# Eight-core state-space layer: early rows of B and C by broadcast loads instead of GpSimd broadcasts, first output tile's additions moved to GpSimd

**Profiler page.** One profiled execution on the slowest core, in us unless ns is written; L12 is line 12 of the kernel. 1 busy time (PEld: TensorE's weight loads), 2 busy tenths in 40 slices (PEclk: granted clock), 3 DMA queues, 4 the chain that ended last, 5 costly groups with the idle time before them and its releaser, 6 DMA issues. The chain is left out here.

```text
span 721.6 us, 8363 instructions; the slowest of 8 cores (713.3 to 721.6 us)
## 1 busy us (share of the span) xinstructions
PE 600.0 (83%) x2234; PEld 330.8 (46%) x2234; DVE 611.9 (85%) x1190; ACT 416.3 (58%) x1008; POOL 415.5 (58%) x201
## 2 busy tenths in 40 slices
PE   3999989999655777687588898898888779997997
PEld 2634444478533444344344444454354445453543
DVE  5999998348816999999999999999999999986522
ACT  2740104224326887877878878788788887751110
POOL 1180000000728989879879989989898998822000
PEclk9999999999956898988989999999999999998799
DMA  8312323147216007100100110200102300008101
GB/s 250 103 58 79 96 51 97 59 121 219 72 35 143 31 0 233 34 0 31 33 0 31 31 60 30 91 19 14 31 20 86 104 30 1 1 0 262 49 29 45
DMA packets 22320, 48.34 MB, mean 67 GB/s; under 512 B 4944, under 2 KB 10304, under 8 KB 21888
## 3 DMA queue, kind: packets, MB, share of 16 engines
q1 hardware_dynamic: 21552, 45.23, 20.7%
q10 hardware_dynamic: 720, 2.58, 1.2%
HBM read 45.89 MB, written 1.87 MB: 66 GB/s over the span
## 5 line engine op out<-in xcount | busy, mean ns | idle before, releaser
L952 POOL TENSOR_TENSOR drive<-du,raw_bc 128x1280 f32<-128x1280 f32 (+1 forms) x97 | 263.3, 2729 | 32.9 <-DVE pair L983 21.5
L983 DVE TENSOR_TENSOR_SCAN pair<-pair,drive 128x642 f32<-128x642 f32 x96 | 143.6, 1496 | 0.0
L1109 PE MATMUL y_ps<-s4T,ident 128*128 128x320 f32 x256 | 89.2, 473 | 47.2 <-DVE s4T L989 47.1
L866 ACT ACTIVATE pair<-span,a_par 128x320 f32<-128x320 f32 x256 | 124.9, 518 | 0.0
L607 PE MATMUL u_ps<-xnT,w_place 128*128 128x512 f32 (+1 forms) x304 | 113.5, 532 | 1.9 <-ACT raw_bc L280 1.6
L1109 PE MATMUL y_ps<-prod,ident 128*128 128x320 f32 x256 | 89.8, 476 | 22.4 <-DVE prod L989 22.4
L857 ACT ACTIVATE warm_decay<-span,a_par 128x320 f32<-128x320 f32 x128 | 66.9, 522 | 45.3 <-DVE warm_decay L977 45.1
L1109 PEld LDWEIGHTS y_ps<-s4T,ident 128*128 128x128 f32 x256 | 48.3, 203 | 92.8 <-DVE s4T L989 74.4
L410 POOL PARTITION_BROADCAST raw_bc<-w_place x16 | 12.0, 749 | 132.9 <-DMA t_swp<-ssmT 132.9
L1051 PE MATMUL dt_ps<-xnT,w_g_sb 128*128 128x320 f32 x256 | 85.8, 446 | 0.0
L952 POOL TENSOR_TENSOR w_place<-du,raw_bc 128x1280 f32<-128x1280 f32 x32 | 78.4, 2449 | 3.8 <-DVE pair L983 3.1
(11 more groups left out here) (250 smaller groups left out, 887.3 us busy)
## 6 DMA issues: line engine op xcount, KB each, us to landing
w_place<-in_w_u SPq DMA_DIRECT2D x32, 512.0 KB, 3.7
w_g_sb<-in_w_g SPq DMA_DIRECT2D x16, 512.0 KB, 3.5
w_place<-in_w_out SPq DMA_DIRECT2D x4, 1280.0 KB, 9.6
w_place<-in_w_out SPq DMA_DIRECT2D x3, 1024.0 KB, 6.8
w_place<-in_rows ACTq DMA_DIRECT2D x4, 512.0 KB, 7.6
w_a_sb<-in_w_a SPq DMA_DIRECT2D x1, 2048.0 KB, 12.2
w_b_sb<-in_w_b SPq DMA_DIRECT2D x1, 2048.0 KB, 18.2
raw_bc<-bc_scr SPq DMA_DIRECT2D x4, 268.0 KB, 8.8
```

The costliest lines, as they stand in the source:

```text
L866: act.activation(by_state(p)[:, x, 1:], span[:, c % 2, step], ACT.Exp, scale=a_par[:, k:k + 1]).then_inc(fexp_ok, 1)
L952: pool.tensor_tensor(to, steps_u, rows, ALU.mult).then_inc(drive_ok, many)
L983: dve.tensor_tensor_scan(states[p % 2], states[p % 2], drive[p % RING_U][:, 1], 0.0, ALU.mult, ALU.add).then_inc(scan_ok, 1)
L1109: mm = pe.matmul(y_ps, ident[:], prod[p % RING_C][:, x], start=False, stop=(n == N - 1 and x == PAIR - 1))
```

**Old kernel.**

| | us |
|---|---|
| median of 3 runs | 724.82 (722.97 to 731.5) |
| the profiled execution's own time | 723.38 |
| its span on core 2 (all cores: 713.3 to 721.6) | 721.6 |
| PE busy | 600.0 (83%) |
| DVE busy | 611.9 (85%) |
| ACT busy | 416.3 (58%) |
| POOL busy | 415.5 (58%) |

**Reference program.**

```python
h = concatenate([s4d_kernel(log_dt, x, ...), txt], axis=1)          # 128 + 512 rows of 1024
h = h + mamba(layernorm(h))
h = h + experts(layernorm(h))                                        # top 16 of 64, rank 8

def mamba(h):
    u, gate = split(h @ W_in.T)                                      # 2048 channels each
    u = silu(causal_conv(u, taps=4) + conv_b)
    dt, B, C = split(u @ Wx.T, [64, 80])                             # 64, 16 and 16 features
    dt, B, C = rmsnorm(dt), rmsnorm(B), rmsnorm(C)
    delta = softplus(dt @ Wdt.T + dt_bias)
    state_t = exp(delta_t * A) * state_{t-1} + (delta_t * u_t) * B_t # 16 states per channel
    y_t = sum_n(state_t[n] * C_t[n]) + u_t * D
    return (y * silu(gate)) @ W_out.T
```

**Patch.** In the front part the eight staging DMAs and the 32 GpSimd broadcasts, with the GpSimd product behind them, are gone. SyncE stores the early slots of B and C to a scratch in memory, and after its last weight load issues broadcast loads (one row of memory to 128 partitions) of states 0 to 7, in five groups of three DMAs; the scan part issues states 8 to 15 between the loads of the late slots. GpSimd adds the residual rows of the first output tile to the S4D rows in the front part, and at the end of the scan part the partial sums of that tile. The output part then neither loads those rows nor makes these two additions on VectorE.

```diff
-STAGED, BC_DVE, BC_PE = 4, 3, 6
-BC_FROM = (6, 8, 12)
+BC_DVE, BC_PE = 3, 6
+EARLY_FROM, LATE_FROM, IN_FRONT = (0, 1, 2, 4, 6, 8, 12), (6, 8, 12), 5
...
+def load_bc(eng, scr, b_bc, c_bc, slots, lo, hi, done):
+    rows = halves_of(scr)
+    for x in range(2):
+        eng.dma_start(b_bc[:, lo:hi, WARM * x + slots.start:WARM * x + slots.stop], rows[lo:hi, x, slots].partition_broadcast(P)).then_inc(done, DMA)
+    eng.dma_start(c_bc[:, lo:hi, slots], rows[N + lo:N + hi, 1, slots].partition_broadcast(P)).then_inc(done, DMA)
...
 # front part, SyncE
             for j in range(RING_W, 2 * DC):
                 load_wu(j)
-                g = j - DC - BC_EARLY_AFTER
-                if 0 <= g < N // STAGED:
-                    need(sp, ssm_ok, 1)
-                    stage_bc(sp, halves_of(ssmT[R:R + N])[:, :, BC_LATE:], ssmT[R + N:RBC, WARM + BC_LATE:], stage, g, st_ld)
+                if j == DC + RING_W:
+                    sp.wait_ge(ln_tr, TXT_TILES + 1)
+                    sp.dma_start(xs[:], a["rows"][WARM:WARM + P, :]).then_inc(res_ld, DMA)
+                if j == DC + BC_EARLY_AFTER:
+                    sp.wait_ge(ssm_ok, 1)
+                    sp.dma_start(halves_of(a["bc_scr"])[:, :, BC_LATE:], halves_of(ssmT[R:RBC, :])[:, :, BC_LATE:]).then_inc(keep["bc_st"], DMA)
...
+            sp.wait_ge(keep["bc_st"], DMA)
+            for g, lo in enumerate(EARLY_FROM[:IN_FRONT]):
+                load_bc(sp, a["bc_scr"], keep["b_bc"], keep["c_bc"], slice(BC_LATE, WARM), lo, EARLY_FROM[g + 1], keep["bc_ld"][g])
...
 # front part, GpSimd
-            pool.wait_ge(st_ld, DMA * 2 * N // STAGED)
-            for n in range(N):
-                g, q = divmod(n, STAGED)
-                for to, row in ((halves_of(keep["b_bc"][:, n]), stage[0]), (keep["c_bc"][:, n], stage[1])):
-                    pool.partition_broadcast(to[..., BC_LATE:], row[32 * q:32 * q + 1, g]).then_inc(spread, 1)
-            pool.wait_ge(spread, 2 * N)
-            tt("p0", br, br, ALU.mult)
+            pool.wait_ge(res_ld, DMA)
+            link(pool.tensor_scalar(s4_rows[:], s4_rows[:], flags[:, 0:1], 1.0, ALU.mult, ALU.mult))
+            link(pool.tensor_tensor(s4_rows[:], s4_rows[:], xs[:], ALU.add))
...
 # scan part, SyncE
-            rows = halves_of(a["bc_scr"])
-            sp.dma_start(rows[:, :, late], halves_of(ssmT[R:RBC, :])[:, :, late]).then_inc(bc_st, DMA)
+            sp.dma_start(halves_of(a["bc_scr"])[:, :, late], halves_of(ssmT[R:RBC, :])[:, :, late]).then_inc(bc_st, DMA)
+            load_early(IN_FRONT)
+            sp.wait_ge(bc_st, DMA)
+            load_late(0)
             sp.dma_start(w_g[:, 0], a["w_g"][0]).then_inc(wg_ld[0], DMA)
-            sp.wait_ge(bc_st, DMA)
-            for g, lo in enumerate(BC_FROM):
...
+            load_late(1)
+            load_early(IN_FRONT + 1)
+            load_late(2)
...
 # scan part, GpSimd
-                    elif c == 0 and n in BC_FROM:
-                        pool.wait_ge(bc_ld[BC_FROM.index(n)], 3 * DMA)
+                    elif c == 0 and n in LATE_FROM:
+                        pool.wait_ge(late_ld[LATE_FROM.index(n)], 3 * DMA)
+                    if c == 0 and n in EARLY_FROM:
+                        pool.wait_ge(keep["bc_ld"][EARLY_FROM.index(n)], 3 * DMA)
...
+            for at, (half, tile) in enumerate(O_UNITS):
+                if tile == 0:
+                    pool.wait_ge(unit_cp, len(O_UNITS) * (len(GROUPS) - 2) + at + 1 + (at > O_UNITS.index((None, O_TILES - 1))))
+                    cols = two(keep["s4_rows"][:, 512 * half:512 * half + 512])
+                    pool.tensor_tensor(cols, cols, partial(at), ALU.add)
...
 # output part, SyncE
-            load_rows(0)
             load_rows(1)
...
 # output part, VectorE
-                    dve.tensor_tensor(h[0:n, i, cols], h[0:n, i, cols], out_half(i, x), ALU.add).then_inc(h2_ok, 1)
+                    dve.tensor_tensor(h[0:n, i, cols], h[0:n, i, cols] if i else s4_rows[:, cols], out_half(i, x), ALU.add).then_inc(h2_ok, 1)
...
-            dve.wait_ge(h_ld[0], DMA)
-            dve.scalar_tensor_tensor(out=h[:, 0], in0=s4_rows[:], scalar=flags[:, 0:1], in1=h[:, 0],
-                                     op0=ALU.mult, op1=ALU.add).then_inc(h2_res, 1)
-            add_partial(dve, 0)
             moments(0)
```

More of the change, by code:

```diff
@@ L170, in front_part @@
         SIZE = {EARLY: 2 * (WARM - LATE_SLOTS), LATE: 2 * LATE_SLOTS}
[L171 to L176, removed]
+        ssm, ssm_t, ssm_r = (room_r[0:RBC, 2 * TOK + TOK * x:2 * TOK + TOK * (x + 1)] for x in range(3))
         rms_w, warm_live, group = sb("rms_w", [RBC, 1]), sb("warm_live", [RBC, 1]), sb("group", [RBC, RBC])
@@ L202, in front_part @@
         CST = 12
-        st_ld, spread = sem("st_ld"), sem("spread")
+        res_ld = sem("res_ld")
         block = ctx.enter_context(nc.Block())
@@ L743, in scan_part @@
         STEPS = DC * N
-        bc_mm, bc_cp, bc_cp_act, bc_st, bc_ld = sem("bc_mm"), sem("bc_cp"), sem("bc_cp_act"), sem("bc_st"), [sem(f"bc_ld{g}") for g in range(len(BC_FROM))]
+        bc_mm, bc_cp, bc_cp_act, bc_st, late_ld = sem("bc_mm"), sem("bc_cp"), sem("bc_cp_act"), sem("late_st"), [sem(f"late_ld{g}") for g in range(len(LATE_FROM))]
         bc_ps = (y_bank, *(pair_bank[x][:, 512 * y:512 * y + 512] for x in (1, 0) for y in range(2)), warm_bank)
@@ L780, in load_wo, with load_early, load_late @@
                              ).then_inc(wo_ld[x], DMA)
-            rows = halves_of(a["bc_scr"])
-            sp.dma_start(rows[:, :, late], halves_of(ssmT[R:RBC, :])[:, :, late]).then_inc(bc_st, DMA)
-            sp.dma_start(w_g[:, 0], a["w_g"][0]).then_inc(wg_ld[0], DMA)
-            sp.wait_ge(bc_st, DMA)
-            for g, lo in enumerate(BC_FROM):
[L788 to L791, removed]
+            def load_early(g):
+                load_bc(sp, a["bc_scr"], b_bc, c_bc, slice(BC_LATE, WARM), EARLY_FROM[g], (*EARLY_FROM, N)[g + 1], keep["bc_ld"][g])
+            def load_late(g):
+                load_bc(sp, a["bc_scr"], b_bc, c_bc, late, LATE_FROM[g], (*LATE_FROM, N)[g + 1], late_ld[g])
+            sp.dma_start(halves_of(a["bc_scr"])[:, :, late], halves_of(ssmT[R:RBC, :])[:, :, late]).then_inc(bc_st, DMA)
+            load_early(IN_FRONT)
+            sp.wait_ge(bc_st, DMA)
+            load_late(0)
+            sp.dma_start(w_g[:, 0], a["w_g"][0]).then_inc(wg_ld[0], DMA)
+            load_late(1)
+            load_early(IN_FRONT + 1)
+            load_late(2)
             for c in range(1, DC):
@@ L1137, in output_part @@
         wo_ld = keep["wo_ld"]
-        names = ("o_set o_mm h2_res h2_ok o_bn o_stat o_root o_newton xn_ok xt_mm xt_cp q_mm "
+        names = ("o_set o_mm h2_ok o_bn o_stat o_root o_newton xn_ok xt_mm xt_cp q_mm "
                  "q_cp z_mm s_mm sel sel_exp zg_ok zt_mm zt_cp f_mm out_ok").split()
-        (o_set, o_mm, h2_res, h2_ok, o_bn, o_stat, o_root, o_newton, xn_ok, xt_mm, xt_cp, q_mm,
+        (o_set, o_mm, h2_ok, o_bn, o_stat, o_root, o_newton, xn_ok, xt_mm, xt_cp, q_mm,
          q_cp, z_mm, s_mm, sel, sel_exp, zg_ok, zt_mm, zt_cp, f_mm, out_ok) = (sem(x) for x in names)
@@ L1221, in add_partial @@
             eng.wait_ge(h_ld[i], DMA)
-            if i == 0:
-                eng.wait_ge(h2_res, 1)
             for at, (half, tile) in enumerate(O_UNITS):
@@ L1240, in moments @@
                 dve.wait_ge(o_mm, 2 * i + 2)
-                dve.wait_ge(h2_part[i], 2)
+                if i:
+                    dve.wait_ge(h2_part[i], 2)
                 for x in range(2):
                     cols = slice(512 * x, 512 * x + 512)
-                    dve.tensor_tensor(h[0:n, i, cols], h[0:n, i, cols], out_half(i, x), ALU.add).then_inc(h2_ok, 1)
+                    dve.tensor_tensor(h[0:n, i, cols], h[0:n, i, cols] if i else s4_rows[:, cols], out_half(i, x), ALU.add).then_inc(h2_ok, 1)
                 for x in range(2):
@@ L1420, in build @@
             keep["b_bc"] = keep["raw_bc"][:].rearrange("p (n t) -> p n t", n=N)[:, :, 0:TOK]
+            keep["bc_st"] = sem("bc_st")
+            keep["bc_ld"] = [sem(f"bc_ld{g}") for g in range(len(EARLY_FROM))]
             front_part(nc, a, sem, keep)
```

**After the run.** The kernel needs nearly the same time, 0.41% less.

The changed kernel takes 721.26 us (median of 17 runs, 717.88 to 729.85) against 724.82 us before: the ratio is 0.9959 with a 95% interval of 0.9942 to 0.9977, about 3 us faster. The profiled execution took 719.81 us; its span on the slowest core (core 5) is 718.0 us. 714 us had been forecast, with a range of 708 to 721. In some executions of these kernels the cores of one die show a lower granted clock and the time is up to 7% longer: the medians here include those runs, the ratios leave them out.

The account below looks back on a forecast made before the run. VectorE bounds the unchanged scan loop; the change acts at two joints where every engine waits for the last. Gains of 6.9, 4.3 and 0.5 less 1.0 make 10.7 us: 714 us against 724.8, range 708 to 721.

Parts of the forecast that it names:

- The step that failed: First 25 us of the scan: 3 MB of early rows share it with the late rows, at most 1 us lost.
- GpSimd's four pairs of lead: First 25 us of the scan: GpSimd runs up to four pairs ahead, so at most 1 us is lost.
- The packet size: Broadcast loads of early rows: packets of 1,000 bytes, about 3 MB before the scan and 3 MB in it.
- The start of the scan part: Front to scan: without broadcasts and closing product, the scan starts about 0.9 us after VectorE, near 203.7; 6.9 us gained.
- SyncE's 15 loads: End of the front part: at 1.0 to 1.3 us each, issued by 197 to 201 us, ahead of VectorE.
- The output part: First output tile: about 3.6 us from waits and additions, 0.7 from earlier rows of tile 1; 4.3 us gained.
- the clock's 0 to 3 us: Output part, 16 products at a partly halved clock: a shorter pause may return 0 to 3 us; none to 1 counted.
- The way to the other side: No gain: loads at 2.0 us each hold the scan's start until 212, first-chunk rows 5 us late; about 727 us.
- The two joints: Front to scan and the output, where every engine waits for the last one: gains of 6.9 and 4.3 us.

**Why the prediction was wrong.**

The main cause of the small gain is that half of the early rows of B and C, those of states 8 to 15, are loaded inside the scan part, in the same queue as the late rows, and the two together land too late. GpSimd waits 16.3 us for them in the first chunk on the slowest core, and the scan part grows by 10.5 us in the median core and 14.2 us on the slowest. With those early rows alone put back to GpSimd broadcasts in the front part, the scan part went back from 450.9 to 438.9 us and the kernel took 711.4 us in place of 721.3.

Point by point:

- **The step that failed: the early rows left over were to "share the first 25 us of the scan with the late rows", at most 1 us lost.** This stretch was mis-sized by about 10 us. In the profile 6.10 MB move from 204 to 244 us, 153 GB/s with the 16 engines 78% busy, and the last row that GpSimd needs lands 42 us after the part's start; 6.10 MB in 25 us would have taken 244 GB/s. The trace before already had the rate: with the late rows and the weight loads beside them, the DMA engines moved 152 GB/s at a share of 0.72 from 211 to 231 us. GpSimd's four pairs of lead cover a late row only if GpSimd has built that lead, and in the first chunk it had not: it needs 2.45 to 2.9 us for a pair, VectorE about 3.
- **What was late were the late rows themselves.** Both long waits on the slowest core, 8.47 and 7.80 us, ended when late rows landed (of states 8 to 11 and of 12 to 15), which stood in the queue behind early rows of the same states. The early rows of states 8 to 11 had landed 14 us before the first of these waits ended. Their order in the queue was part of the change, and no run changes the order alone.
- **The packet size was wrong too.** The early rows are 186 slots long, 744 bytes, not 1,000, so each half of the load is 2.3 MB and not 3 MB. That error favoured the change, and it was still too slow. With half of each early row left out of the loads inside the scan part, at the same number of packets, the time went from 721.3 to 713.3 us, so bytes set the landing more than packets do.
- **The start of the scan part: 6.9 us forecast, 8.3 us measured in the median core.** The mechanism holds. The joint had been held by a GpSimd product 7.12 us behind its last broadcast, and that hold is gone. SyncE's 15 loads were out by 201.9 us on the slowest core, where 197 to 201 had been estimated, and 1 us behind VectorE, where they had been expected ahead of it; on one other core the part started 2.6 us behind VectorE for the same reason. Of the 8.3 us some 1.5 us are VectorE's own earlier end, which had not been counted: its 128x262 multiply-adds took 0.65 us each beside the broadcasts and 0.48 us without them.
- **The loads were not needed for most of that gain.** With GpSimd's 32 broadcasts kept and only the product behind them taken away (the additions of the output part moved as well), the scan part started at 202.8 us against 209.6 before, and that kernel took 709.1 us in its one run. The 7 us belong to the change from a broadcast to an ordinary product. The Trainium skill, GPSIMD Engine Reference, Instruction dispatch, states that the first call to freshly loaded GpSimd code pays about 6 us with no visible instruction; the trace agrees in size, with 6.6 to 7.7 us of idle time that no instruction fills. No run here shows that the idle time is that load of code.
- **The short joint gave something more that had not been counted.** On five cores TensorE's clock stands at 1.00 as the scan part begins, where it was at 0.50 to 0.57 on all eight, and VectorE's first scan starts about 3 us sooner. So the late rows cost more than the longer scan part shows: the first chunk took 39.2 us in place of 27.1 in the median core, 12.1 us more, and 15.7 us more on the slowest.
- **The output part: 4.3 us forecast, 6.5 us measured in the median core, 9.5 us on the slowest.** Between the start of the part and the first transposes 3.6 us were saved, as forecast (12.5 to 8.9). The rest was mis-sized: of the clock's 0 to 3 us at most 1 was counted, and only for the 16 products. Before, on the slowest core, TensorE was busy 0.48 us of 4 us while it waited for VectorE, and then ran at half clock; router products took 3.57 us, transposes 1.97 and the next 16 products 9.96. After, they took 1.91, 1.09 and 7.13, which is 5.4 us together. On the seven other cores those 16 products took 7.13 us before as well, so what came back there was in the router products (3.17 to 3.57 us before, 1.91 after) and the transposes. The part took 66.1 to 71.5 us before and 61.9 to 62.7 on seven of eight cores after. On the eighth it took 67.1 us: there TensorE waited 2.3 us for VectorE at the second tile, its clock fell to 0.50, and its 16 products took 10.01 us. The moved additions alone gave 716.1 us, 7.5 us faster than before.
- **The way to the other side was half right.** It named rows that come late in the first chunk, at 5 us; the scan part grew by 10.5. It also had SyncE hold the joint until 212 us with 2.0 us for each load; the 15 loads took 18.5 us, 1.2 us each, and did not. The two joints together gave 3.6 us more than forecast; this is why the time ends at 721 and not above 724.8, and that the miss is no larger is luck, since the errors have opposite signs.

What stays open: the two halves do not add up exactly. The loaded rows alone gave 1.0017 (0.9983 to 1.0052) and the additions alone 0.9896, together about 6 us faster, and the whole change gave 3 us; the intervals reach that far, and in its profiled execution the whole change had a scan part 5 us longer than the loaded rows alone. The cores of the changed kernel differ by up to 14 us in the scan part, and the trace shows where: GpSimd waits 3.5 and 4.8 us for DMA on the two cores with the shortest scan parts and 12.2 to 16.5 us on the others, and the same loads have all landed 29 us after the part's start on one core and 42 us on another. Why they land later on some cores is not shown. A second queue, or another order of late and early rows, was not tried.

**What to carry to other kernels.**

When loads replace on-chip work, add up their bytes against the first moment at which each row is used, at the rate that the trace shows for packets of that size, and not against the average idle share of the DMA engines. Loads that are put ahead of others in a queue delay those too: here the rows that came too late had been in time before. Before taking away an engine's work because the engine holds a joint, look at what its last instruction waits for: here one leftover product behind the broadcasts was the 7 us. An addition moved off the path is worth more than its length where its wait also lets TensorE's clock fall.

**What the runs showed of the hardware.**

- An ordinary GpSimd product behind a series of `partition_broadcast` starts 6.6 to 7.7 us after the last one's recorded end, on all eight cores of three kernels, whether the broadcasts are long (0.80 and 0.62 us) or of half the elements. With 16 broadcasts and broadcast loads in the DMA queue meanwhile it was 10.9 to 18.9 us on the eight cores; what lengthens it was not tried. When the broadcasts are the last GpSimd work of a part, the next part starts without it.
- A 128x262 multiply-add on VectorE took 0.65 us (median) while full-length `partition_broadcast`s ran on GpSimd, 0.52 us beside half-length ones and 0.48 us without them, on every core.
- Loads of 744-byte and 536-byte rows spread to 128 partitions moved 153 GB/s, 512 KB weight loads among them, at a share of 0.78 of the 16 engines, with all eight cores loading; the 512 KB weight loads of the front part moved 212 GB/s at 0.75 (162 to 180 us, before).
- With the additions alone moved, the output part takes 61.8 to 62.0 us on all eight cores, where it took 66.1 to 71.5 us before. Before, the 16 products behind the second tile's transposes took 9.96 us at a partly halved clock on one core and 7.13 us on the seven others.
